# Layer 3 of a four-layer graph network: one pair of windowed-sum matmuls per turn in two column groups, in place of one matmul per batch

## The chip, the core and the metric

The kernel runs on one core of a Trainium2 chip. The metric is device time in microseconds, the median of three executions. A trace of one further execution is what the rows below come from.

The engines that matter here: TensorE (PE in the rows; PEld is its load of stationary operands) multiplies into PSUM, VectorE (DVE) and ScalarE (ACT) work between PSUM and SBUF, GpSimd (POOL) issues indirect DMAs, SyncE (SP) issues plain DMAs. Each engine runs its own stream of instructions in order, and streams meet only in semaphores.

## What is computed

3125 nodes with 16 features, 103125 edges sorted by destination, four layers. Each layer takes the source row of every edge, forms a message, and sums the messages by destination node. The third layer (index 2 in the code) has one 16x16 matrix for each of 8 edge types:

```python
A = edge_emb[edge_type].reshape(-1, MSG_DIM, HID_DIM)      # 8 types
msg = jnp.einsum('emh,eh->em', A, features[edge_src])
m = jax.ops.segment_sum(msg, edge_dst, num_segments=n_nodes)
# then a gated update of the features from m, and a layer norm
```

The first layer weighs messages by an edge weight, the second takes a mean, the fourth has 90 types and a score for each edge. Each is followed by a residual and a layer norm. All is fp32.

## The kernel before

**Tiling.** The edges lie in 806 tiles of 128 (one edge per partition), 13 tiles to a batch, 62 batches, two batches (q = 0 and 1, in two sets of buffers) to a turn, 31 turns. Since edges are sorted by destination, a batch touches nodes in a window of 128, whose start is fixed by the batch (`STEP1`, `STEP2`). In a tile, an edge's destination is one of `W` = 8 slots, so a batch has 104 slots, and a slot belongs to one node of the window.

**Source rows.** Of the 13 tiles of a batch 4 (q = 0) or 5 (q = 1) are gathered by GpSimd's indirect DMAs (`gather`, L584). The other 9 or 8 are picked by TensorE: 15 matmuls of 128x128 by 128x80 a tile against one-hots in SBUF (`pick`, L1441), which SyncE loads from DRAM (`load_half`, L466), each half when the picks that read that buffer last are done. VectorE masks and folds what was picked (L1044, L1052).

**A batch of layer 3 on its way** (layer 3 is `layer == 2` in the code). ScalarE waits for the gather, copies the row numbers for the gather two batches on (`fill`, L640) and with VectorE splits the rows into three bf16 parts (L689, L1081, L691, L1090). TensorE's `scatter` (L1472) sums each tile's edges by type and slot into PSUM, 13 matmuls. ScalarE copies that out (`take_slots`, L650), TensorE's `mix_types` (L1486) multiplies by the 8 type matrices in four column groups of 32, ScalarE copies (`take_mixed`, L659), `turn_slots` (L1498) folds the four groups and lays the slots on partitions, ScalarE copies the 104x16 result into `slots[:, q]` (`take_turned`, L667). Then `add_slots` (L1409) multiplies it by `win[:, q]`, the 104x128 one-hot of slot by node that VectorE makes (`make_window`, L953): 16 features x 128 nodes, into one PSUM bank (`WINDOW_BANK`). VectorE adds these to `spread` at the window's columns (`add_window`, L960). An fp32 matmul shows in the trace as two passes.

**The order of the work.** It is written out by hand in `body` of each engine's `picking`. TensorE in body b picks the first half of batch b+2, mixes b-1, picks the second half of b+2, turns b-1, scatters b, and adds b-1. So each engine works on several batches at once, VectorE and ScalarE in body b two batches ahead of TensorE's scatter. The steady part is a loop of 29 turns (`Fori`, L1539 on TensorE) with two bodies in it, q = 0 and q = 1, between two batches ahead and two behind; the end of an iteration lies right behind the add of body q = 1.

**The waits of the add.** It waits for `turned_out` (the copy L667 of the batch that was turned just before, while the scatter runs), for `win_ready`, and for `window_taken` (the bank is free). Those that wait on its semaphore `window_ready` are VectorE's `add_window` and `make_window` (the buffer `win[:, q]` is free) and ScalarE's `take_slots` and `take_turned`.

**The end of the layer.** When all windows are added, `collect` turns `spread` (16 partitions x 3200 columns, a 128-column piece at a time, L1418) into PSUM and VectorE copies it into `agg` (L989). The other layers have three bf16 parts side by side there and add them up with L992.

Of the kernel before, what the change touches and what calls it, by code (L numbers as in the profile page):

```python
# [61 lines left out]
SLOT_BANK = {0: 6, 1: 6, 2: 4, 3: 6}  # L62
TURN_BANK, WINDOW_BANK = 6, 7
TURN_AT = {2: 128, 3: 256}

COL_GROUPS, GROUP_COLS = 4, 32
HALF = 5
# [34 lines left out]
def gnn_kernel(nc, a, tables, out):  # L102
# [4 lines left out]
    with ExitStack() as ctx:  # L107
# [720 lines left out]
        def _(dve):  # L828
# [114 lines left out]
            def near_link(ins):  # L943
                near.mark(ins)
                dve.wait_ge(near.sem, near.value())
# [10 lines left out]
            def add_window(layer, b, q, turn):  # L956

                dve.wait_ge(window_ready[layer], b + 3)
                at, c = bass.ds(turn * STEP2 + q * STEP1, P), OUT_COLS[layer]
                V.tensor_tensor(spread[0:c, at], spread[0:c, at], psum[0:c, WINDOW_BANK, 0:P],  # L960
                                ALU.add).then_inc(window_taken[layer], 1)

            def make_onehots(b, q):
# [8 lines left out]

            def collect(layer):

                c = OUT_COLS[layer]
                dve.wait_ge(window_taken[layer], BATCHES + 1)
                dve.sem_inc(spread_ready, 1)
                if layer == 0:
                    for q in range(2):
                        dve.wait_ge(lookup_saved[q], 16 * TURNS)  # L980
                    dve.wait_ge(iota_done, 3)
                    make_onehots(0, 0)
                dve.wait_ge(sums_ready, layer + 1)

                def by_bank(t):
                    return t.rearrange("p (b h) d -> p b h d", b=5)

                back = turned(c)
                near_link(V.tensor_copy(by_bank(agg[:]), back[:, :, :, 0:D]))  # L989
                if layer < 2:  # L990
                    for k in range(1, PARTS):
                        near_link(V.tensor_tensor(by_bank(agg[:]), by_bank(agg[:]), back[:, :, :, k * D:(k + 1) * D], ALU.add))  # L992
                if layer == 1:
                    near_link(V.tensor_copy(inv_count[:].rearrange("p (b h) -> p b h", b=5), back[:, :, :, c - 1]))
                if layer == 3:
                    near_link(V.tensor_copy(by_bank(agg2[:]), back[:, :, :, D:2 * D]))
                dve.sem_inc(sums_taken, 1)

            def picking(layer):
# [31 lines left out]
                def body(b, q, turn, following, before):  # L1031
# [40 lines left out]
                    if layer == 2:  # L1072
# [10 lines left out]
                        if before >= 2:  # L1083
                            make_window(layer, b - 2, q)
                        between()
                        if before >= 3:
                            add_window(layer, b - 3, 1 - q, turn - 2 + q)
                    if layer < 3:
                        dve.wait_ge(part2_ready[layer], b + 1)
                        V.tensor_tensor(par[:, :, 2, :], rest[:], par[:, :, 1, :], ALU.subtract).then_inc(moving_ready[layer], 1)  # L1090
# [39 lines left out]
                for q in range(2):  # L1130
                    body(BATCHES - 2 + q, q, TURNS - 1, False, 4)
                make_window(layer, BATCHES - 2, 0)
                add_window(layer, BATCHES - 3, 1, TURNS - 2)
                make_window(layer, BATCHES - 1, 1)
                for q in range(2):
# [218 lines left out]
        def _(pe):  # L1354
# [25 lines left out]
            def far_layer(layer):  # L1380
                c = FAR_COLS[layer]

                for b in range(FAR_BANKS[layer]):
                    nc.tensor.matmul(psum[:, b, :], zeros[:, 0:P], zeros[:], start=True, stop=False)
                with pe.Fori(0, TILES) as i:
# [14 lines left out]
            def add_slots(layer, b, q):  # L1400
# [4 lines left out]
                else:  # L1405
# [3 lines left out]
                nc.tensor.matmul(psum[0:c, WINDOW_BANK, 0:P], slots[:, q, 0:c], win[:, q, :],  # L1409
                                 start=True, stop=True).then_inc(window_ready[layer], 1)  # L1410

            def collect(layer):

                c = OUT_COLS[layer]
                pe.wait_ge(spread_ready, layer + 1)
                for h in range(HI):
                    piece = spread[0:c, MARGIN + h * P:MARGIN + (h + 1) * P]
# [3 lines left out]
            def picking(layer):  # L1421
# [84 lines left out]
                def body(b, q, turn, following, before):  # L1506
# [13 lines left out]
                    if layer >= 2:  # L1520
                        if layer == 2 and before:
                            turn_slots(b - 1, 1 - q)
                        scatter(b, q)
                        if before:
                            add_slots(layer, b - 1, 1 - q)
                    else:
                        if before:
# [17 lines left out]
                    mix_types(BATCHES - 1)  # L1545
                if layer >= 2:
                    turn_slots(BATCHES - 1, 1)
                add_slots(layer, BATCHES - 1, 1)
                collect(layer)

            def counting():
# [195 lines left out]
```

## Time and profile before

| | us |
|---|---|
| median of 3 runs | 1649.54 (1648.11 to 1651.2) |
| the profiled execution | 1654.37 |
| its span, first to last instruction | 1652.5 |
| layer 3, first pick to the end of its last copy out of PSUM | about 668 to 1075 of the span |
| TensorE busy over the span | 1492.0 (90%) |
| VectorE, ScalarE, GpSimd busy | 1294.4, 472.4, 906.7 |

Rows give the start in the span and a duration. Durations of matmuls overlap, since they are pipelined, so what an operation costs TensorE is read from the distance between starts. "x2" is the count of merged records, and the brackets say how long the engine had been idle and what ended that.

### The profile page before, as it was taken

How to read it: one execution, taken by the hardware profiler on the slowest of the kernel's cores; microseconds unless marked ns; L12 is line 12 of the kernel's file. 1: busy time of each engine (PE TensorE's matmuls, PEld its weight loads, DVE VectorE, ACT ScalarE, POOL GpSimd, SP SyncE). 2: the span in 40 equal slices, each digit the busy share in tenths (PEclk: the TensorE clock that was granted, in tenths of full speed). 3: DMA queues.
4: the chain of work that ended last, by engine and by line, in shares of the span. 5: the costliest groups of instructions: out<-in, count | busy, mean ns of one | idle time of the engine just before them, and what ended most of it. 6: DMA issues, size and time to landing. Idle time of an engine off the chain costs nothing.

```text
span 1652.5 us, 76759 instructions
## 1 busy us (share of the span) xinstructions
PE 1492.0 (90%) x32002; PEld 1320.4 (80%) x32002; DVE 1294.4 (78%) x2307; ACT 472.4 (29%) x1305; POOL 906.7 (55%) x910
## 2 busy tenths in 40 slices
PE   3899999999888887999999999857899999999995
PEld 3889989998755656899989999723788888888884
DVE  8689989998799996465655566455799999999997
ACT  0122222222388883133333333333111111111111
POOL 1466666776000000677777777400777777777772
PEclk9999999999699997899999999855999999999997
DMA  5889989998100005777777777349556556565651
GB/s 145 308 302 321 314 286 320 320 324 280 37 0 0 0 0 67 197 234 218 232 211 221 227 228 224 104 177 365 175 175 197 182 183 198 175 204 175 202 179 42
DMA packets 206505, 320.23 MB, mean 194 GB/s; under 512 B 44801, under 2 KB 186369, under 8 KB 198273
## 3 DMA queue, kind: packets, MB, share of 16 engines
q1 hardware_dynamic: 176086, 311.87, 56.5%
q0 software_dynamic: 28768, 7.61, 4.8%
q8 instruction: 29, 0.48, 0.1%
q10 hardware_dynamic: 1610, 0.18, 0.1%
q14 instruction: 12, 0.09, 0.0%
HBM read 207.46 MB, written 112.12 MB: 193 GB/s over the span
## 4 chain that ended last, share of the span: by engine, by line
PE 45%; DMA 19%; DVE 16%; issue 11%; POOL 5%; ACT 2%; SPq 1%; DVEq 1%; POOLq 0%; ACTq 0%
PE psum L1441 30%; DMA rows<-rows,row_ring 10%; DVE room L968 7%; POOL rows L584 5%; DMA wide_room<-edge_codes 4%; PE psum L1454 4%; PE psum L1409 2%; DMA rows<-attr 2%; PE psum L1474 1%; PE psum L1682 1%; PE psum L1469 1%; DMA room<-edge_codes 1%; DVE msg L1111 1%; DMA rows<-in_x,row_ring 1%; PE psum L1486 1%
## 5 line engine op out<-in xcount | busy, mean ns | idle before, releaser
L584 POOL DMA_INDIRECT rows<-rows,row_ring x651 | 653.2, 1003 | 557.1 <-issue 532.3
L1441 PE MATMUL psum<-xparts,room 128*128 128x80 bf16 x22785 | 870.4, 203 | 18.9 <-DVE masked L1044 5.6
L1441 PEld LDWEIGHTS psum<-xparts,room 128*128 128x128 bf16 x22785 | 839.9, 101 | 46.5 <-issue 41.2
L584 POOL DMA_INDIRECT rows<-in_x,row_ring x248 | 245.6, 990 | 163.2 <-issue 92.8
L1044 DVE TENSOR_TENSOR masked<-psum,in_group 128x720 f32<-128x720 f32 (+2 forms) x186 | 155.4, 835 | 127.6 <-PE psum L1441 117.7
L968 DVE TENSOR_TENSOR room<-catT,src_codes 128x1792 bf16<-128x1792 f16 x124 | 161.9, 1345 | 8.8 <-issue 8.0
L722 ACT CAST room<-psum 128x1000 bf16<-128x1000 f32 x186 | 157.8, 888 | 36.3 <-PE psum L1564 36.1
L1023 DVE TENSOR_SCALAR room<-room,block_code 128x1152 bf16<-128x1152 f16 x310 | 160.4, 521 | 7.1 <-DMA room<-edge_codes 6.2
L1454 PE MATMUL psum<-wrel_parts,wide_room 90*128 90x256 bf16 x1302 | 152.9, 273 | 0.0
L1454 PEld LDWEIGHTS psum<-wrel_parts,wide_room 90*128 90x128 bf16 x1302 | 122.3, 98 | 25.2 <-issue 11.7
L1564 PE MATMUL psum<-room 128*128 128x200 bf16 x806 | 105.5, 257 | 37.4 <-ACT room L722 25.9
L1105 DVE TENSOR_TENSOR band_room<-psum,source_x 128x1792 f32<-128x1792 f32 x62 | 124.4, 2006 | 1.7 <-PE psum L1454 1.6
L1111 DVE TENSOR_REDUCE msg<-band_room 128x112 f32<-128x1792 f32 x62 | 124.3, 2005 | 0.1
L1564 PEld LDWEIGHTS psum<-room 128*128 128x128 bf16 x806 | 62.2, 99 | 67.7 <-ACT room L722 64.9
L676 ACT COPY msg<-rows 128x96 f32<-128x96 f32 x62 | 16.9, 272 | 347.4 <-DMA rows<-rows,row_ring 347.4
L1409 PE MATMUL psum<-win,slots 104*48 104x128 f32 (+3 forms) x496 | 102.4, 289 | 11.1 <-DVE spread L960 9.7
L1052 DVE TENSOR_REDUCE rows<-masked 128x144 f32<-128x720 f32 x124 | 109.0, 879 | 2.2
L640 ACT CAST row_ring<-row_number 128x4 int32 (+5 forms) x186 | 35.9, 194 | 186.7 <-DMA rows<-rows,row_ring 128.2
L1081 DVE TENSOR_TENSOR rest<-rows,parts 128x208 f32<-128x208 f32 x62 | 23.3, 376 | 77.3 <-ACT parts L689 74.0
L960 DVE TENSOR_TENSOR spread<-spread,psum 49x128 f32 (+6 forms) x248 | 67.5, 272 | 17.9 <-PE psum L1409 17.7
L953 DVE TENSOR_SCALAR win<-count,slot_code 104x128 f32<-104x128 f16 x248 | 71.4, 288 | 0.0
L1075 DVE TENSOR_TENSOR wide_room<-count,typed_slot 128x832 bf16<-128x832 f16 x62 | 62.9, 1014 | 0.0
(190 smaller groups left out, 1328.8 us busy)
## 6 DMA issues: line engine op xcount, KB each, us to landing
pick_one_hots<-room SPq DMA_DIRECT2D x62, 1440.0 KB
room<-pick_one_hots SPq DMA_DIRECT2D x62, 1120.0 KB
room<-pick_one_hots SPq DMA_DIRECT2D x62, 800.0 KB
room<-pick_one_hots SPq DMA_DIRECT2D x31, 640.0 KB
rows<-attr SPq DMA_DIRECT2D x25, 765.0 KB, 8.2
room<-edge_codes SPq DMA_DIRECT2D x62, 288.0 KB
room<-pick_one_hots SPq DMA_DIRECT2D x31, 480.0 KB
wide_room<-edge_codes SPq DMA_DIRECT2D x62, 224.0 KB
```

Of the source, the lines that this page charges most:

```text
L584: nc.gpsimd.indirect_dma_start(rows[:, q, t, 0:width], None, table_of(layer), bass.IndirectOffsetOnAxis(row_ring[:, q, t:t + 1], 0)).then_ ...
L722: nc.scalar.copy(tall[:, q, 0:HI * SLOTS].rearrange("p (h t w) -> p t h w", h=HI, w=W)[:, lo:hi], gang_sums((q + k) % 2, hi - lo).rearrang ...
L968: last = V.tensor_tensor(edge_onehot[:, q, :, lo:hi, :], count_twice[:, 0:hi - lo, :].unsqueeze(1).to_broadcast(shape), code.unsqueeze(2). ...
L1023: last = V.tensor_scalar(lookup[:, q, k, 0:n * P], code_all[:, q, 0:n * P], block_code[:, k:k + 1], None, ALU.is_equal)
L1044: V.tensor_tensor(mask.rearrange("p (t d a) -> p t d a", t=n, a=GROUPS), picked_rows(layer, q).rearrange("p t (d a) -> p t d a", a=GROUPS) ...
L1052: V.tensor_reduce(row, mask.rearrange("p (t d a) -> p t d a", t=n, a=GROUPS), AX.X, ALU.add).then_inc(reduced[layer], 1)
L1105: V.tensor_tensor(prod.rearrange("p (t o i) -> p t o i", t=n, o=D), mats.rearrange("p (t o i) -> p t o i", t=n, o=D), source.unsqueeze(2). ...
L1111: V.tensor_reduce(msg[:, q, first:T, :], prod.rearrange("p (t o i) -> p t o i", t=n, o=D), AX.X, ALU.add)
L1409: nc.tensor.matmul(psum[0:c, WINDOW_BANK, 0:P], slots[:, q, 0:c], win[:, q, :], start=True, stop=True).then_inc(window_ready[layer], 1)
L1441: last = nc.tensor.matmul(picked_rows(layer, q)[:, t, :], one_hots[:, q, j, t * P:(t + 1) * P], xparts[:, j, k, :], start=j == 0 and k == ...
L1454: last = nc.tensor.matmul(matrices[:, t * D * D:(t + 1) * D * D], type_lookup[0:RELS, q, t * P:(t + 1) * P], type_parts[:, k, :], start=k ...
L1564: last = nc.tensor.matmul(gang_sums((q + k) % 2, hi - lo)[:, t - lo, :], edge_onehot[:, q, t // 2, 0:P, t % 2], edge_onehot[:, q, t // 2, ...
```

## The change

It touches layer 3 alone. TensorE's body q = 1 no longer adds. Body q = 0 adds the two batches before it, b-2 and b-1, by `add_two`: two matmuls of the same size as before, the one of q = 0 into PSUM partitions 0 to 15, the one of q = 1 into partitions 32 to 47 of the same bank, so that they lie in two column groups of the array. VectorE takes both windows in its body q = 0, each into its own partitions of `spread` (0 to 15 and 32 to 47), and none in body q = 1. `collect` then turns 48 partitions and not 16, and one more VectorE operation adds the two halves. The wait on `cat_ready` is in the branch for inputs whose edges don't fit the windows, which does not run here.

```diff
+SIDE = 32
@@ add_window
-                at, c = bass.ds(turn * STEP2 + q * STEP1, P), OUT_COLS[layer]
-                V.tensor_tensor(spread[0:c, at], spread[0:c, at], psum[0:c, WINDOW_BANK, 0:P],
+                at, lo = bass.ds(turn * STEP2 + q * STEP1, P), SIDE * q if layer == 2 else 0
+                hi = lo + OUT_COLS[layer]
+                V.tensor_tensor(spread[lo:hi, at], spread[lo:hi, at], psum[lo:hi, WINDOW_BANK, 0:P],
                                 ALU.add).then_inc(window_taken[layer], 1)
@@ collect (VectorE)
-                c = OUT_COLS[layer]
+                c = OUT_COLS[layer] if layer != 2 else SIDE + D
...
                 near_link(V.tensor_copy(by_bank(agg[:]), back[:, :, :, 0:D]))
+                if layer == 2:
+                    near_link(V.tensor_tensor(by_bank(agg[:]), by_bank(agg[:]), back[:, :, :, SIDE:SIDE + D], ALU.add))
@@ body of picking (VectorE), layer 2
-                        if before >= 3:
-                            add_window(layer, b - 3, 1 - q, turn - 2 + q)
+                        if before >= 4 and q == 0:
+                            add_window(layer, b - 4, 0, turn - 2)
+                            add_window(layer, b - 3, 1, turn - 2)
@@ end of picking (VectorE)
                 make_window(layer, BATCHES - 2, 0)
+                if layer == 2:
+                    add_window(layer, BATCHES - 4, 0, TURNS - 2)
                 add_window(layer, BATCHES - 3, 1, TURNS - 2)
@@ TensorE
+            def add_two(b):
+
+                pe.wait_ge(turned_out[2], b + 3)
+                pe.wait_ge(win_ready[2], b + 2)
+                pe.wait_ge(window_taken[2], b + 1)
+                for q in range(2):
+                    nc.tensor.matmul(psum[SIDE * q:SIDE * q + D, WINDOW_BANK, 0:P], slots[:, q, 0:D], win[:, q, :],
+                                     start=True, stop=True).then_inc(window_ready[2], 1)
@@ body of picking (TensorE)
                         scatter(b, q)
-                        if before:
+                        if layer == 2 and before and q == 0:
+                            add_two(b - 2)
+                        if layer == 3 and before:
                             add_slots(layer, b - 1, 1 - q)
@@ end of picking (TensorE)
-                add_slots(layer, BATCHES - 1, 1)
+                if layer == 2:
+                    add_two(BATCHES - 2)
+                else:
+                    add_slots(layer, BATCHES - 1, 1)
```

TensorE, the loop of layer 3, from the scatter of body q = 0 to the end of the iteration; before (L1472 is the scatter, L1409 the add, L1441 the picks, L1486 mixes, L1498 turns):

```order
L1472 MATMUL psum<-wide_room,parts 48x64 x12
L1409 MATMUL psum<-win,slots 16x128 [waits window_taken2,win_ready2,turned_out2]
L1435 REGISTER_ALU
L1441 MATMUL psum<-xparts,room 128x80 [waits half_loaded0_1,picked_taken2]
...
L1498 MATMUL psum<-fold,slots_mixed 104x16 [waits mixed_out,turned_out2,slots_out2]
L1472 MATMUL psum<-wide_room,parts 48x64 [waits slots_out2,moving_ready2]
L1472 MATMUL psum<-wide_room,parts 48x64 x12
L1409 MATMUL psum<-win,slots 16x128 [waits window_taken2,win_ready2,turned_out2]
L1539 REGISTER_ALU
L1539 COMPARE_AND_BRANCH
```

The same place in the changed kernel (scatter L1491, add L1428, picks L1460, turn L1517, end of the loop L1560):

```order
L1491 MATMUL psum<-wide_room,parts 48x64 x12
L1426 REGISTER_ALU [waits win_ready2,turned_out2]
L1428 MATMUL psum<-win,slots 16x128 [waits window_taken2]
L1428 MATMUL psum<-win,slots 16x128
L1454 REGISTER_ALU
L1460 MATMUL psum<-xparts,room 128x80 [waits half_loaded0_1,picked_taken2]
...
L1517 MATMUL psum<-fold,slots_mixed 104x16 [waits mixed_out,turned_out2,slots_out2]
L1491 MATMUL psum<-wide_room,parts 48x64 [waits slots_out2,moving_ready2]
L1491 MATMUL psum<-wide_room,parts 48x64 x12
L1560 REGISTER_ALU
L1560 COMPARE_AND_BRANCH
```

The add ahead of the branch, with its wait for `turned_out`, is gone, and both adds stand behind the scatter of body q = 0, where the wait now sits on a register instruction.

VectorE, the last instructions of body q = 0 and of body q = 1 in the same loop, before (L1081 is the second split, L953 the window's one-hot, L960 the add to `spread`, L1090 the third split):

```order
L1081 TENSOR_TENSOR rest<-rows,parts 128x208 [waits part1_ready2,reduced2,gathered2_0]
...
L953 TENSOR_SCALAR win<-count,slot_code 104x128
L960 ISA [waits window_ready2]
L960 TENSOR_TENSOR spread<-spread,psum 16x128
L1090 TENSOR_TENSOR parts<-rest,parts 128x13x16 [waits part2_ready2]
...
L1081 TENSOR_TENSOR rest<-rows,parts 128x208 [waits part1_ready2,reduced2,gathered2_1]
L953 ISA [waits window_ready2]
L953 TENSOR_SCALAR win<-count,slot_code 104x128
L960 ISA [waits window_ready2]
L960 TENSOR_TENSOR spread<-spread,psum 16x128
L1090 TENSOR_TENSOR parts<-rest,parts 128x13x16 [waits part2_ready2]
```

and in the changed kernel (L1086, L955, L963, L1096):

```order
L1086 TENSOR_TENSOR rest<-rows,parts 128x208 [waits part1_ready2,reduced2,gathered2_0]
...
L955 TENSOR_SCALAR win<-count,slot_code 104x128
L963 ISA [waits window_ready2]
L963 TENSOR_TENSOR spread<-spread,psum 16x128
L963 ISA [waits window_ready2]
L963 TENSOR_TENSOR spread<-spread,psum 16x128
L1096 TENSOR_TENSOR parts<-rest,parts 128x13x16 [waits part2_ready2]
...
L1086 TENSOR_TENSOR rest<-rows,parts 128x208 [waits part1_ready2,reduced2,gathered2_1]
L955 ISA [waits window_ready2]
L955 TENSOR_SCALAR win<-count,slot_code 104x128
L1096 TENSOR_TENSOR parts<-rest,parts 128x13x16 [waits part2_ready2]
```

The add of body q = 1 has moved into body q = 0, behind that body's own.

## Rows read from the trace of the kernel before

**Rows 1.** The page: busy time of TensorE, and its granted clock in slices.

```profile
PE 1492.0 (90%) x32002; PEld 1320.4 (80%) x32002; DVE 1294.4 (78%) x2307; ACT 472.4 (29%) x1305; POOL 906.7 (55%) x910
PEclk9999999999699997899999999855999999999997
```

**Rows 2.** Busy time of each engine in layer 3's steady part.

```profile
690.00:1060.00 370.00, 365.52 (x9311) 333.44 (x9309) 219.92 (x407) 117.78 (x348) 283.60 (x262) 1.00 0.74 218
```

**Rows 3.** Who waited for whom, 690 to 1060 us: total, times, longest.

```profile
PE psum L1498 <- ACT slots_mixed L659: 2.7, 3, 1.8
DVE masked L1044 <- PE psum L1441: 75.6, 51, 2.1
ACT row_ring L640 <- DMA rows<-rows,row_ring: 107.8, 57, 5.2
SPq L466 <- PE psum L1441: 268.4, 112, 5.1
```

**Rows 4.** Timeline of TensorE, one turn of layer 3: start, duration, operation.

```profile
901.43 0.56 PE L1472 MATMUL psum<-wide_room,parts 128*48 128x64 bf16 x13
901.92 0.39 PE L1409 MATMUL psum<-win,slots 104*16 104x128 f32 x2
902.24 2.86 PE L1441 MATMUL psum<-xparts,room 128*128 128x80 bf16 x75
905.03 0.56 PE L1486 MATMUL psum<-wide_room,emb 48*32 48x104 f32 x16
905.52 1.79 PE L1441 MATMUL psum<-xparts,room 128*128 128x80 bf16 x45
907.14 0.33 PE L1498 MATMUL psum<-fold,slots_mixed 128*104 128x16 f32 x2
907.40 0.56 PE L1472 MATMUL psum<-wide_room,parts 128*48 128x64 bf16 x13
907.89 0.39 PE L1409 MATMUL psum<-win,slots 104*16 104x128 f32 x2
908.35 2.86 PE L1441 MATMUL psum<-xparts,room 128*128 128x80 bf16 x75
...
914.87 2.86 PE L1441 MATMUL psum<-xparts,room 128*128 128x80 bf16 x75
```

**Rows 5.** Timeline of TensorE in layer 1, scatter and next pick, both bodies.

```profile
201.38 0.50 PE L1469 MATMUL psum<-parts,band_room 128*128 128x48 bf16 x13
201.72 5.00 PE L1441 MATMUL psum<-xparts,room 128*128 128x80 bf16 x135
...
207.00 0.50 PE L1469 MATMUL psum<-parts,band_room 128*128 128x48 bf16 x13
207.34 5.00 PE L1441 MATMUL psum<-xparts,room 128*128 128x80 bf16 x135
```

**Rows 6.** Groups of instructions by line and form, 690 to 1058 us.

```profile
L584 POOL DMA_INDIRECT rows<-rows,row_ring x261 | 282.7, 1083 | 85.4 <-issue 73.8 <-DVE rest L1081 6.4 <-ACT row_ring L640 5.2
L1409 PE MATMUL psum<-win,slots 104*16 104x128 f32 x116 | 22.8, 278 | 0.0
```

**Rows 7.** Timeline of ScalarE: fills that follow landed gathers, and the mixed copy.

```profile
699.71 0.19 ACT L640 CAST row_ring<-row_number 128x4 int32 x1 [2.20 <-DMA rows<-rows,row_ring]
...
711.48 0.19 ACT L640 CAST row_ring<-row_number 128x4 int32 x1 [1.31 <-DMA rows<-rows,row_ring]
...
904.10 0.19 ACT L640 CAST row_ring<-row_number 128x4 int32 x1 [1.24 <-DMA rows<-rows,row_ring]
905.66 0.24 ACT L659 COPY slots_mixed<-psum 128x104 f32<-128x104 f32 x1 [0.19 <-PE psum L1486]
...
916.77 0.19 ACT L640 CAST row_ring<-row_number 128x4 int32 x1 [1.28 <-DMA rows<-rows,row_ring]
```

**Rows 8.** Timeline of the layer's end.

```profile
1071.34 0.28 DVE L960 TENSOR_TENSOR spread<-spread,psum 16x128 f32<-16x128 f32 x1 [2.94 <-PE psum L1409]
...
1074.62 0.58 DVE L989 COPY agg<-psum 128x400 f32<-128x400 f32 x1 [3.00 <-PE psum L1418]
1075.53 0.57 DVE L1309 COPY cat<-agg 128x400 f32<-128x400 f32 x1 [0.34 <-DVE agg L989]
```

**Rows 9.** VectorE's addition of a further part in `collect`, layers 1 and 2.

```profile
L992 DVE TENSOR_TENSOR agg<-agg,psum 128x400 f32<-128x400 f32 x4 | 2.3, 571 | 0.1
```

More of the change, by code:

```diff
@@ L1381, in far_layer @@
                 c = FAR_COLS[layer]
+                if layer == 2:
+                    pe.wait_ge(cat_ready, 3)
                 for b in range(FAR_BANKS[layer]):
@@ L1410, in add_slots @@
                                  start=True, stop=True).then_inc(window_ready[layer], 1)
+            def add_two(b):
[5 more added lines that the diff above has]
+                                     start=True, stop=True).then_inc(window_ready[2], 1)
             def collect(layer):
-                c = OUT_COLS[layer]
+                c = OUT_COLS[layer] if layer != 2 else SIDE + D
                 pe.wait_ge(spread_ready, layer + 1)
@@ L1547, in picking @@
                     turn_slots(BATCHES - 1, 1)
-                add_slots(layer, BATCHES - 1, 1)
+                if layer == 2:
+                    add_two(BATCHES - 2)
+                else:
+                    add_slots(layer, BATCHES - 1, 1)
                 collect(layer)
```

## The prediction

> **What bounds the kernel now.** I read the page first, for the engine that is busiest, then the busy time of the stretch that the change touches, then who waits for whom there, and last the timeline of one turn. TensorE is busy 90% of the span [rows 1]. In layer 3's steady part, 690 to 1060 us, it is busy 365.5 of 370 us at full granted clock, with VectorE at 219.9 and ScalarE at 117.8 [rows 2]. TensorE waited there for others 2.7 us in all, three times; VectorE waited 75.6 us for TensorE's picks, and SyncE's loads of one-hots waited 268.4 us for them [rows 3]. So in this layer what TensorE does between two picks is time, nearly one for one, and VectorE's and ScalarE's part is not.
>
> One turn of TensorE lasts 914.87 - 902.24 = 12.63 us [rows 4]. In body q = 0 the add starts at 901.92 and the next pick at 902.24: 0.32 us. In body q = 1 the add starts at 907.89 and the next pick at 908.35: 0.46 us. The same two passes take 0.14 us more there, where the loop ends behind the add. Those 0.46 us are what the change aims at.
>
> **Body q = 1: the add goes.** What comes behind the scatter is then the pick. The scatter's 13 matmuls take 0.49 us from their start to the add's start [rows 4], and that holds some switch from one shape of the array to another; the pick is also of another shape than the scatter. I let the pick start where the add started, which is a saving of 0.46 us. This asks that the end of the loop cost nothing when no add stands ahead of it. In layer 1 a scatter stands last in the body: from its start to the next pick are 201.72 - 201.38 = 0.34 us in one body and 207.34 - 207.00 = 0.34 in the other [rows 5], and one of the two holds the end of the loop, so there it is hidden. My reading of layer 3's 0.14 us is that the add waits for a copy of ScalarE that is made while the scatter runs, so that the instructions of the loop's end (a register operation, a branch, the next wait) start late. In the changed order nothing with a late wait stands there; the turn's wait is for the mixed copy, done at 905.66 + 0.24 = 905.90 [rows 7], 1.2 us before the turn starts at 907.14 [rows 4]. The lower bound of the saving is 0.46 - 0.14 = 0.32, if the loop's end stays exposed. I take 0.46, since layer 1 has the same shape without the cost.
>
> How often: picks follow body 1, 3, ... 57, that is 29 times (the last two batches pick nothing, since all are picked). 29 x 0.46 = **13.3 us saved**; bound 29 x 0.32 = 9.3.
>
> **Body q = 0: one add becomes two in two column groups**, 30 times. The nearest row for matmuls in different column groups is the mix: 16 passes of 104 columns in four groups, 905.52 - 905.03 = 0.49 us from its start to the next pick's [rows 4], or 31 ns a pass. A lone add's two passes lie 0.39 - 0.28 = 0.11 us apart [rows 4, 6]. Passes of 104 columns one behind the other would be some 0.09 each, 16 of them 1.4 us; four abreast they are 4 x 0.09 = 0.36, and with 0.1 for the switch that is the row. So groups run abreast, both passes of them, and the second add costs next to nothing. Its price lies between 0 and two whole passes, 0.22. I take 0.01, as in the mix: 30 x 0.01 = **0.3 us added**; bound 30 x 0.22 = 6.6. The mix has 48 rows where the add has 104, which is why I keep the upper end.
>
> The 0.32 us from add to pick are two passes at 0.11 and some 0.1 more. The Trainium skill, TensorEngine Tiling (Array Packing), section Tiling Modes, says that changing the mode of the array, and not just the tile, drains TensorE. By that rule the pair stays in one mode and pays one switch where two batches paid two, but the switch from scatter to pick in body q = 1 remains. The trace agrees with its 0.1. The Trainium skill, TensorE: Matmul & The Clock Gate, section "The cost: per-tile semaphore tail", says that increments at the end of tiles that run together come one after the other, about 26 ns each. Both adds increment here, so by that page 30 x 0.026 = 0.8 us would be added, as an estimate; the sum would be 0.8 smaller. No row shows it.
>
> **The adds' waits.** The pair waits for what the second of the two adds waited for before, at the same place: the copy of the batch turned just before. Queued behind it on TensorE is the next pick, as before. It also waits on a register instruction now, ahead of the two matmuls, where the wait was on the matmul. That instruction falls in the scatter's 0.49 us and I cost it at nothing; were it exposed, it would be 0.1, or 3 us. The first of the two adds is one batch late. Who waits for it: ScalarE's copy after an even scatter, which now needs the first add done and so starts some 0.3 us later. It started at about 902.0, takes 0.85, and the mix that reads it starts at 905.03 [rows 4]: about 2 us of cover. VectorE takes both windows in its body q = 0 (0.28 each [rows 8]) and is then 0.28 late once a turn, in front of a wait for picks that averages 75.6 / 51 = 1.5 us [rows 3]. Nothing of it reaches TensorE.
>
> **The layer's end**, once, all on the path. The last two windows are now added one behind the other: + 0.28 [rows 8], and about 0.04 for the wait between. 25 transposes of 48 partitions for 16: the same count, so about 0.05 by the tail of the last one. One more addition out of PSUM: 0.57 [rows 9] and a wait of 0.04, in the gap that now lies between the copy and its reader [rows 8]. Together **1.0 us added**. Bounds 0.8 and 1.3.
>
> **Sum.** -13.3 + 0.3 + 1.0 = -12.0 us. The profiled execution is 1654.37 with its span at 1652.5, so it would be 1642.4. The median lies 4.83 below that execution and I move it by the same amount: 1649.54 - 12.0 = 1637.5. I keep 0.5 of the gain back for what follows and say 1638.0.
>
> **What is late next.** The gather. ScalarE waits for it in 57 of 58 batches, 107.8 us [rows 3], and then fills the numbers for the gather two batches on, so gather, landing, fill, gather is a loop of its own with a period of one turn. GpSimd issues 9 gathers a turn, 261 in 368 us with 282.7 busy and 85.4 idle [rows 6]; without the excess in some of them that is 1.25 each, 11.25 us a turn. Late in the layer the fills come 916.77 - 904.10 = 12.67 apart, TensorE's own pace. Early in it they came 711.48 - 699.71 = 11.77 apart [rows 7] while TensorE's pace was the same. So this loop can run faster than the 12.63 - 0.45 = 12.18 that TensorE would need, but with only 0.4 us to spare. It is also covered: the mixed copy follows the fill on ScalarE, and is done about 1.2 us before the turn needs it. When a gather lands late, TensorE stalls a little (2.7 us in the layer now) and the loop catches up more slowly than before.
>
> **The rivals.**
>
> A, the gather loop takes over. It holds the turn at about 12.4 and half of the gain is lost: 29 x 0.23 = 6.7, less 1.0, gives 1643.8. For it: the small distance between 12.18 and 11.77, and the packed DMA engines (busy share 0.74 [rows 2]). Against it: 11.77 was seen, and the fills now keep the pace of TensorE, which a loop with a pace of its own would not do. 14%.
>
> B, the two adds run one behind the other, in one or both passes: 3.3 to 6.6 us lost, 1641 to 1644.5. Against it: the mix. 8%.
>
> C, the loop's end stays exposed in body q = 1: 29 x 0.14 = 4.1 lost, 1642. Against it: layer 1. 8%.
>
> D, slower. The faster picks ask for one-hots earlier (the loads wait for picks [rows 3]), more of that traffic lies on top of each gather, and gathers land later than now. It decides if the landing grows so that the gather loop takes over 12.63 + 0.03 (the 1.0 at the end over 31 turns) and more; at 12.9 a turn it would be 31 x 0.27 + 1 = 9.4 slower, 1659. For it: 107.8 us of waits for landings. Against it: the bytes of a turn are the same, and less than 4% more per us can hardly lengthen a landing by that. 4%.
>
> E, nothing to be seen: A in full, with the gather loop at 12.6, 1650. 4%. That the change does not do what it says I exclude by the order, where the add in body q = 1 is gone.
>
> **The numbers.** The forecast itself, 1636 to 1640.5, has 62%. A, B, C take 30%, D 4%, E 4%. A range of 1634.5 to 1645.5 holds the forecast, B, C and nearly all of A. About 0.2%, 3.3 us, is what a measurement of this kernel can tell from no change: faster by more than that 0.91, within it 0.05, slower 0.04.
>
> **What the changed profile would show.** In layer 3's timeline of TensorE, from the scatter of body q = 1 to the next pick 0.49 to 0.52 us, not 0.63 (rival C) or 0.95. In body q = 0, four passes of the add and 0.33 from its start to the pick; 0.45 or 0.55 would be rival B. A turn of 12.17 to 12.2; fills on ScalarE that distance apart; TensorE's waits for L659's counterpart under 4 us. If these waits are 5 to 10 us, it is rival A. At the end, an addition of 0.57 us after the copy, and two additions to `spread` back to back. The prediction is wrong at its root if a turn is shorter and the layer is not, which would put the loss into stalls.

## The result: 9 us faster, and the trace of the changed kernel

Five runs of the changed kernel have a median of 1641.51 us (1638.28 to 1644.98), five of the kernel before 1650.58: a ratio of 0.9946, interval 0.9933 to 0.996. The forecast was 1638.0 in a range of 1634.5 to 1645.5. A second set of six runs, at 1643.17 beside 1652.11 for the kernel before, gave 0.9942 (0.992 to 0.9964).

The profiled execution's span is 1641.7 us, 10.8 below the span before. The first line is the page's busy times (they answer to [rows 1]); the second is the stretch 690 to 1048 us of layer 3, with the same columns as [rows 2]; the third is TensorE's waits on other engines, 690 to 1040 us, as in [rows 3].

```profile
PE 1482.3 (90%) x32002; PEld 1319.8 (80%) x32002; DVE 1296.2 (79%) x2308; ACT 472.7 (29%) x1305; POOL 895.4 (55%) x910
...
690.00:1048.00 358.00, 355.38 (x9321) 331.77 (x9318) 223.84 (x408) 117.81 (x348) 272.62 (x262) 1.00 0.75 225
...
PE psum L1517 <- ACT slots_mixed L661: 1.8, 3, 0.9
```

TensorE is still the engine that sets the pace of layer 3, and it waits there as little as before. What has changed is in the timeline of one turn, which answers to [rows 4] (L1460 are the picks, L1505 the mix, L1517 the turn, L1491 the scatter, L1428 the two adds):

```profile
901.27 2.86 PE L1460 MATMUL psum<-xparts,room 128*128 128x80 bf16 x75
...
906.97 0.56 PE L1491 MATMUL psum<-wide_room,parts 128*48 128x64 bf16 x13
907.46 0.40 PE L1428 MATMUL psum<-win,slots 104*16 104x128 f32 x4
907.80 2.86 PE L1460 MATMUL psum<-xparts,room 128*128 128x80 bf16 x75
...
912.96 0.56 PE L1491 MATMUL psum<-wide_room,parts 128*48 128x64 bf16 x13
913.45 0.75 PE L1460 MATMUL psum<-xparts,room 128*128 128x80 bf16 x16
```

A turn is 913.45 - 901.27 = 12.18 us, where it was 12.63. In body q = 1 the pick follows 0.49 us behind the scatter's start, where it was 0.95. In body q = 0 four passes of the add stand where two stood, and the pick follows 907.80 - 907.46 = 0.34 us behind, where it was 0.32: the second add costs 10 to 20 ns (the median over 28 turns is 0.34 here and 0.33 when the kernel was profiled again).

The layer's end, VectorE. It answers to [rows 8]:

```profile
1059.62 0.59 DVE L963 TENSOR_TENSOR spread<-spread,psum 16x128 f32<-16x128 f32 x2 [6.49 <-PE psum L1428]
1063.26 0.57 DVE L992 COPY agg<-psum 128x400 f32<-128x400 f32 x1 [3.05 <-PE psum L1437]
1063.87 0.57 DVE L994 TENSOR_TENSOR agg<-agg,psum 128x400 f32<-128x400 f32 x1
1064.78 0.57 DVE L1317 COPY cat<-agg 128x400 f32<-128x400 f32 x1 [0.34 <-DVE agg L994]
```

Two additions to `spread` take 0.59 and not 0.28, and the join L994, the addition of the two halves, is new. From the copy L992 to its reader L1317 it is now 1.52 us; it was 0.91.

Where the time of layer 3 went, from the starts of its operations in the timelines. "Steady" is from the third scatter to the 59th, 28 turns; the steady turn is the median of these. The layer's first pick is at 661.80 us in the kernel before, not at the 668 of the table of its profile. "First transpose" is the first operation of `collect`.

| profile | steady turn | layer start to third scatter | steady | 59th scatter to first transpose | first transpose to layer 4 |
|---|---|---|---|---|---|
| before | 12.63 | 34.3 | 356.9 | 18.8 | 77.2 |
| old (kernel before, again) | 12.58 | 36.0 | 354.2 | 18.7 | 76.9 |
| after | 12.18 | 36.1 | 343.8 | 19.4 | 77.4 |
| again (changed kernel, again) | 12.18 | 35.6 | 343.2 | 19.0 | 77.5 |

The steady part is 12.0 us shorter in the mean of two against two. The last two columns are each about 0.4 longer. The layer's start varies as much between two profiles of the kernel before (34.3 and 36.0) as between the kernels.

### The profile page after: what moved, and what is told of

It is laid out like the page before. It is cut to its first block, busy times and chain, and to the rows that moved or that the text cites. A ratio compares the mean times of both kernels' runs of the same rounds, so it can differ in the third digit from the quotient of the medians.

```text
span 1641.7 us, 76758 instructions
## 1 busy us (share of the span) xinstructions
PE 1482.3 (90%) x32002; PEld 1319.8 (80%) x32002; DVE 1296.2 (79%) x2308; ACT 472.7 (29%) x1305; POOL 895.4 (55%) x910
## 4 chain that ended last, share of the span: by engine, by line
PE 48%; DMA 18%; DVE 16%; issue 10%; POOL 2%; ACT 2%; SPq 1%; DVEq 1%; ACTq 0%; POOLq 0%
PE psum L1460 33%; DMA rows<-rows,row_ring 11%; DVE room L971 7%; DMA wide_room<-edge_codes 3%; PE psum L1473 3%; POOL rows L586 2%; DMA rows<-attr 2%; PE psum L1419 2%; DVE msg L1117 2%; PE psum L1488 1%; PE psum L1493 1%; PE psum L1491 1%; PE psum L1505 1%; PE psum L1706 1%; DMA rows<-in_x,row_ring 1%
## 5 line engine op out<-in xcount | busy, mean ns | idle before, releaser
L586 POOL DMA_INDIRECT rows<-rows,row_ring x651 | 644.0, 989 | 556.3 <-issue 533.2
L1460 PE MATMUL psum<-xparts,room 128*128 128x80 bf16 x22785 | 873.6, 203 | 15.4 <-DVE masked L1049 6.1
L1460 PEld LDWEIGHTS psum<-xparts,room 128*128 128x128 bf16 x22785 | 843.2, 101 | 36.3 <-issue 29.4
L724 ACT CAST room<-psum 128x1000 bf16<-128x1000 f32 x186 | 158.0, 889 | 36.1 <-PE psum L1588 35.9
L1419 PE MATMUL psum<-win,slots 104*48 104x128 f32 (+2 forms) x372 | 77.5, 291 | 10.0 <-DVE spread L963 8.9
L963 DVE TENSOR_TENSOR spread<-spread,psum 49x128 f32 (+6 forms) x248 | 67.4, 272 | 17.3 <-PE psum L1419 9.8
L1086 DVE TENSOR_TENSOR rest<-rows,parts 128x208 f32<-128x208 f32 x62 | 23.3, 376 | 67.2 <-ACT parts L691 65.9
L955 DVE TENSOR_SCALAR win<-count,slot_code 104x128 f32<-104x128 f16 x248 | 70.3, 283 | 1.5 <-PE psum L1428 1.4
```

The source lines that it names most:

```text
L586: nc.gpsimd.indirect_dma_start(rows[:, q, t, 0:width], None, table_of(layer), bass.IndirectOffsetOnAxis(row_ring[:, q, t:t + 1], 0)).then_ ...
L724: nc.scalar.copy(tall[:, q, 0:HI * SLOTS].rearrange("p (h t w) -> p t h w", h=HI, w=W)[:, lo:hi], gang_sums((q + k) % 2, hi - lo).rearrang ...
L1460: last = nc.tensor.matmul(picked_rows(layer, q)[:, t, :], one_hots[:, q, j, t * P:(t + 1) * P], xparts[:, j, k, :], start=j == 0 and k == ...
```

## Experiments

Each kernel was timed beside runs of the kernel before on the same chip, and its ratio is to those.

**The changed kernel again, and the kernel before again.** No edit; the table above has their numbers.

> The changed kernel once more, beside the others, to see its spread and the first batches of layer 3. If the 1.8 us that layer 3's first three batches took longer than in the kernel before come from the change, they come again; if they are the chance of when gathers land, the start to the third scatter lies anywhere between 34 and 37 us.

> The kernel before once more with a profile, to see how its start of layer 3 (start to third scatter 34.3 us) and its slow turns (one of 15.2 us) vary: if by chance, the start lies anywhere from 33 to 38 us as it did in the five kernels with the change, and the steady turn is 12.63 again.

The start to the third scatter was 35.6 and 36.0 us, and in the other kernels below it lay between 33.1 and 38.3, so the 1.8 us that the first two profiles differed by there is not the change. The slow turns in the middle of the layer come in all profiles of both kernels: the kernel before has three of 12.9 to 13.1 in a row there when profiled again, where the first had one of 15.2 with two of 12.9 and 13.1 behind it, and the changed kernel has three of 12.8 to 13.4. Outside of them the second profile of the kernel before has more turns of 12.58 than of 12.63: there the pick of body q = 1 starts 0.42 us behind the add and not 0.46. So the steady turn of the kernel before is 12.58 to 12.63, and the change wins 0.40 to 0.45 us a turn.

**The late wait alone.** To the changed kernel, at the end of body q = 1 on TensorE:

```diff
                             add_two(b - 2)
+                        if layer == 2 and q == 1:
+                            pe.wait_ge(turned_out[2], b + 1)
```

> The changed kernel with one thing put back: at the end of body q = 1 of layer 3 TensorE waits for the copy of the batch just turned, with no matmul behind that wait. Theory (the late wait alone was the cost): the wait is released about 0.33 us after the scatter's start, the end of the loop and the next wait take 0.6 more, so scatter to next pick is 0.9 to 0.95 us where the changed kernel has 0.49, a turn is 12.6 us and nearly all of the gain, 12 us, is gone. Rival (the add's two passes and the switch of the array's shape were the cost): the wait adds 0.14 us a turn at most, a turn is 12.2 to 12.3 and the kernel loses 0 to 4 us.

TensorE, the end of body q = 1, then ScalarE's copy that the wait is for, then what the profile says of TensorE's waits from 700 to 1050 us:

```profile
911.43 0.56 PE L1491 MATMUL psum<-wide_room,parts 128*48 128x64 bf16 x13
912.51 2.85 PE L1460 MATMUL psum<-xparts,room 128*128 128x80 bf16 x75 [0.51 <-DVE masked L1049]
...
911.54 0.17 ACT L669 COPY slots<-psum 104x16 f32<-104x16 f32 x1 [1.61 <-PE psum L1517]
...
PE psum L1460 <- DVE masked L1049: 14.0, 27, 0.6
```

Scatter to pick is 1.08 us, where it is 0.49 without the wait: 0.59 for one wait with no work behind it, more than the theory's 0.41 to 0.46. The turn is 12.75, longer than in the kernel before, and the kernel is at 1658.98 us against 1652.11 for the kernel before (ratio 1.0037, 1.0018 to 1.0056) and 1643.17 for the changed one. The copy is over at 911.71, and TensorE starts 0.8 us later. The profile puts the idle time down to VectorE's mask, which is in the list of waits of that first pick; in the changed kernel the same mask runs from 913.05 to 913.87 us, and that pick starts in the middle of it, at 913.45, with no such idle. The time between is the end of the loop. These are TensorE's own records for the loop's line, first in this kernel (911.4 to 912.6 us), then in the changed one (912 to 913.5 us, its scatter starting at 912.96):

```profile
L1562 PEldq ALU_OP  x1: 32/32/32, 911.7 to 911.7; - x1
L1562 PEldq COMPARE_BRANCH  x1: 207/207/207, 911.8 to 911.8; - x1
L1562 PEldq FUSED_REGOPS  x1: 50/50/50, 912.1 to 912.1; - x1
...
L1560 PEldq ALU_OP  x1: 32/32/32, 912.6 to 912.6; - x1
L1560 PEldq COMPARE_BRANCH  x1: 207/207/207, 912.7 to 912.7; - x1
L1560 PEldq FUSED_REGOPS  x1: 50/50/50, 913.0 to 913.0; - x1
```

With the wait, the branch starts 0.4 us behind the scatter's start; without it, it starts 0.3 us ahead of the scatter, and is over before the scatter starts. In the kernel before it stood at 907.8, 0.4 us behind a scatter at 907.40. From there the two kernels with the late wait run nearly alike up to the load of the pick's first weights. Late_wait first, then the kernel before:

```profile
912.32 0.47 PEld L1460 LDWEIGHTS psum<-xparts,room 128*128 128x128 bf16 x7 [0.44 <-issue]
...
908.35 0.22 PEld L1441 LDWEIGHTS psum<-xparts,room 128*128 128x128 bf16 x5 [0.34 <-issue]
```

The load starts 912.32 - 911.43 = 0.89 us behind the scatter in the one and 908.35 - 907.40 = 0.95 in the other. But in the kernel before the first matmul of the pick starts with it, at 908.35, and in late_wait, where TensorE had been idle, only at 912.51, 0.19 us later.

**An add with no wait.** To the changed kernel, behind the scatter of body q = 1:

```diff
+                        if layer == 2 and q == 1:
+                            nc.tensor.matmul(psum[64:64 + D, WINDOW_BANK, 0:P], ident[0:SLOTS, 0:D], ident[0:SLOTS, :],
+                                             start=True, stop=True)
```

> The changed kernel with a matmul of the add's size put back behind the scatter of body q = 1 in layer 3, on constants and into unused partitions, with no wait at all: what an add costs TensorE when nothing is late. Theory (passes and the switch of shape cost 0.33, as in body q = 0, and the loop's end hides): scatter to next pick 0.81 to 0.83 us where the changed kernel has 0.49, a turn of 12.50. With the late wait alone at 12.75 and both together at 12.63 (the kernel before) that means the two lie over each other and do not add. Rival (the passes cost nothing much, all of the 0.46 was the late wait): 12.2 to 12.3.

```profile
907.00 0.56 PE L1491 MATMUL psum<-wide_room,parts 128*48 128x64 bf16 x13
907.49 0.39 PE L1546 MATMUL psum<-ident 104*16 104x128 f32 x2
907.82 2.86 PE L1460 MATMUL psum<-xparts,room 128*128 128x80 bf16 x75
```

Scatter to pick 0.82 us, the turn 12.50, both as expected (one run, 1654.01 us). So an add costs TensorE 0.33 us by itself, the late wait costs 0.59 by itself, and in the kernel before, where the add's passes ran in the shadow of the end of the loop, both together cost 0.46. They don't add. That the wait alone costs more than wait and add is, by the rows of late_wait, the 0.19 us between the load of the weights and the first matmul, which the kernel before does not have. In late_wait the wait is on the loop's register operation and in the kernel before it was on the matmul; the branch starts 0.4 us behind the scatter in both.

**The wait made early, without pairing.** To the kernel before: the add at the end of body q = 1 stands in the next body, behind the first half of the picks.

```diff
                             pick(b + 2, q, turn + 1, 0, HALF)
+                        if before and q == 0:
+                            add_slots(layer, b - 2, 0)
...
                         scatter(b, q)
-                        if before:
+                        if before and (layer == 3 or q == 0):
                             add_slots(layer, b - 1, 1 - q)
```

> The kernel before with one thing moved: the add that stood at the end of body q = 1 of layer 3 stands in the next body, between the first half of the picks and the mix, where what it waits for is long there. No column groups, no pairing. Theory (of the 0.46 us, 0.14 were the late wait): scatter to pick is 0.49 in body q = 1, picks to mix 0.45 where they were 0.13, a turn of 12.48 to 12.50: 4 us faster than before. Rival (the late wait was all): a turn of 12.2, 12 us faster.

```profile
902.74 0.56 PE L1472 MATMUL psum<-wide_room,parts 128*48 128x64 bf16 x13
903.24 2.86 PE L1441 MATMUL psum<-xparts,room 128*128 128x80 bf16 x75
906.03 0.39 PE L1409 MATMUL psum<-win,slots 104*16 104x128 f32 x2
906.35 0.56 PE L1486 MATMUL psum<-wide_room,emb 48*32 48x104 f32 x16
```

The turn is 12.50 us and the ratio to the kernel before 0.9968 (0.9954 to 0.9982), 1650.16 us against 1655.55 or 5 us, with nothing paired or removed. The add costs 906.35 - 906.03 = 0.32 there, and the pick follows the scatter at once. So of the 0.45 us a turn that the change wins, 0.13 were the late wait and 0.32 the passes and the switch of the array's shape. Against the turns of 12.58 the late wait's part is 0.08.

**One column group.** To the changed kernel: both adds into partitions 0 to 15, in two halves of the bank's columns, and no join.

```diff
-                    nc.tensor.matmul(psum[SIDE * q:SIDE * q + D, WINDOW_BANK, 0:P], slots[:, q, 0:D], win[:, q, :],
+                    nc.tensor.matmul(psum[0:D, WINDOW_BANK, P * q:P * q + P], slots[:, q, 0:D], win[:, q, :],
```

> The changed kernel with both adds in the same column group (partitions 0 to 15, two halves of the bank's columns), so that no halves have to be joined; the adds to the sums are ordered by semaphores. Theory (different column groups run abreast, the same one does not): two more passes of 0.11 us, a turn of 12.40 to 12.42 and not 12.18, 6.6 us more in all, less 0.7 for the join that is gone: 5 to 6.5 us slower than the changed kernel and some 4 faster than the kernel before. Rival (passes overlap in any case): turn 12.18 to 12.22, 0 to 1 us faster than the changed kernel.

```profile
908.52 0.56 PE L1491 MATMUL psum<-wide_room,parts 128*48 128x64 bf16 x13
909.01 0.61 PE L1428 MATMUL psum<-win,slots 104*16 104x128 f32 x4
909.56 2.86 PE L1460 MATMUL psum<-xparts,room 128*128 128x80 bf16 x75
```

The same four passes take 0.55 us to the next pick and not 0.34, the turn is 12.39, and the kernel is at 1649.78 us against 1643.17 for the changed one beside it. The column groups are worth 0.21 us a turn, 6 us over the layer. In the profile the steady part is only 346.9 us, 3.1 to 3.7 above the changed kernel's, since none of its turns is a slow one (12.38 to 12.40 throughout); there are none in late_wait and free_add either. Without the column groups the change gives a ratio of 0.9983 (0.9966 to 0.9999).

**Picks without a third of their work.** In layer 3, the picks leave out the third bf16 part of the features:

```diff
-                            for k in range(PARTS):
+                            n_parts = 2 if layer == 2 else PARTS
+                            for k in range(n_parts):
```

> The changed kernel with the picks of layer 3 made from two of the three bf16 parts of the features, so a third of TensorE's picks is left out and TensorE would need about 9.1 us a turn: this lays bare the loop of gather, landing, fill, gather. Theory (that loop's own pace is that seen early in the layer): a turn of 11.6 to 11.9 us, TensorE waiting some 2.7 us in each, so the changed kernel had 0.3 to 0.6 us to spare. Rival (the loop only followed TensorE, and GpSimd's issue of 9 gathers is the floor): 11.25 to 11.45 us with GpSimd nearly without a gap. Second rival (the landing grows with traffic and its pace is that of before): 12.2 or more, no shorter than in the changed kernel.

Busy time from 700 to 1040 us, and waits in that stretch:

```profile
700.00:1040.00 340.00, 282.34 (x6527) 253.57 (x6528) 213.56 (x389) 110.56 (x334) 250.85 (x251) 0.92 0.78 230
...
PE psum L1518 <- ACT slots_mixed L661: 58.3, 34, 4.4
ACT row_ring L642 <- DMA rows<-rows,row_ring: 120.3, 50, 5.7
```

This kernel has one run, 1643.18 us. TensorE waits 58.3 us of 340 for ScalarE's copy, and that stands behind the wait for gathers. The 28 turns took 344.4 us, 12.30 in the mean, with single turns from 10.6 to 13.9. In the changed kernel they took 343.8 and 343.2, 12.27 in the mean. So with a third of the picks gone, the layer is no faster: neither the theory's pace held nor the first rival's, but the second rival's, 12.2 or more, did. The gather loop's mean pace is that of the changed kernel, give or take 0.05. The 11.77 us early in the layer [rows 7] was a quick turn, of which two_parts has several, and not its mean pace. Nor are the 12.30 a floor: the changed kernel ran its last 15 turns at 12.18 each, and TensorE waited for ScalarE 1.8 us in all. This kernel also asks for its one-hots at other times, and its granted clock is 0.92 in that stretch, so how the loop would run under picks just a little shorter was not measured. That the landings grow with traffic, the second rival's reason, is not shown.

**A leaner end.** To the changed kernel: the join writes where the next step reads, and ScalarE's copy after the scatter no longer waits for the add.

```diff
-                    near_link(V.tensor_tensor(by_bank(agg[:]), by_bank(agg[:]), back[:, :, :, SIDE:SIDE + D], ALU.add))
+                    near_link(V.tensor_tensor(by_bank(cat[:, :, D:2 * D]), by_bank(agg[:]), back[:, :, :, SIDE:SIDE + D], ALU.add))
...
-            link(V.tensor_copy(cat[:, :, D:2 * D], agg[:]))
...
-                    act.wait_ge(window_ready[layer], b + 1)
+                    if layer != 2:
+                        act.wait_ge(window_ready[layer], b + 1)
```

> The changed kernel with two things: the join of the halves writes where the next step reads (one copy of 0.57 us and its gap of 0.3 fall away), and ScalarE's copy after the scatter of layer 3 no longer waits for the windows' matmul, which it does not need. Theory: 0.9 us at the join, and in the last batches, where ScalarE's copy is on the path, 0.4 us more: 1.3 us faster than the changed kernel, the steady turn unchanged at 12.18. Rival (the wait costs in the steady part too): more than 3 us. Rival (the last batches are bound elsewhere): 0.9.

```profile
1062.24 0.57 DVE L993 COPY agg<-psum 128x400 f32<-128x400 f32 x1 [3.05 <-PE psum L1439]
1062.85 0.57 DVE L995 TENSOR_TENSOR cat<-agg,psum 128x400 f32<-128x400 f32 x1
1063.87 0.24 DVE L1324 COPY src_codes<-score_w 128x90 f32<-128x90 f32 x1 [0.45 <-DVE cat L995]
```

From the join to the next operation (L1322 in the changed kernel, 1065.50) it is 1063.87 - 1062.85 = 1.02 us and was 1065.50 - 1063.87 = 1.63: 0.6 saved and not 0.9, since 0.45 us of gap are left. From the 59th scatter to the first transpose it was 18.6 us against 19.4 and 19.0, as the 0.4 of the expectation asks. The ratio to the kernel before is 0.9935 (0.9914 to 0.9956), which can't be told from the changed kernel's 0.9942 to 0.9946. The profile shows layer 4 starting 78.2 us after the first transpose, 0.7 to 0.8 later than in the changed kernel, though the join's 0.6 lies in this stretch. The tables that are written to DRAM there took it back: from the second group of 128x128 transposes (L1376 in the changed kernel) to layer 4 it was 55.7 us, and 54.2 to 54.7 in the nine profiles without this edit, with VectorE waiting 12.3 us for those writes and not the changed kernel's 10.5 and 10.6. The other kernel with the edit, the next one, has 55.2 and 11.9, so it may not be chance. The cause is open.

**The same change in layer 1.** To lean_end: the adds of layer 1 paired in the same way, 48 features each in two column groups of 64, VectorE taking both windows in body q = 0, and the final transposes made multiplications by a 112x48 matrix that joins the halves.

```diff
+SIDES = {0: 64, 2: 32}
...
-                        if before:
-                            add_slots(layer, b - 1, 1 - q)
+                        if before and q == 0:
+                            add_two(layer, b - 2)
                         scatter(b, q)
...
+                    if layer == 0:
+                        piece = spread[0:64 + c, MARGIN + h * P:MARGIN + (h + 1) * P]
+                        last = nc.tensor.matmul(turned(c)[:, h // 5, h % 5, :], piece, join[0:64 + c, :], start=True, stop=True)
+                        continue
```

> The kernel lean_end with the same pairing in layer 1: the windowed sums of two batches in two column groups of 64 (48 features each), joined by the matrix of the final turn. Theory (layer 1 is bound by TensorE, whose turn is 11.24 us): the add in body q = 1 goes (pick to scatter over it 0.48 us, without it 0.04), a turn of 10.8, 29 x 0.44 = 12.8 us less, 2.5 to 3 us more at the layer's end: 10 us faster than lean_end. Rival (DMA engines, 0.90 busy in layer 1 at 308 GB/s, and VectorE at 0.88 of the time, take over): the turn stays above 11.1, and the kernel is 0 to 3 us slower than lean_end for its longer end.

Waits in layer 1, 60 to 415 us, and TensorE's timeline in a turn and at the layer's end:

```profile
PE psum L1471 <- DVE room L1032: 25.3, 25, 4.5
DVE room L1032 <- DMA room<-edge_codes: 24.6, 25, 3.9
...
203.31 5.00 PE L1471 MATMUL psum<-xparts,room 128*128 128x80 bf16 x135
208.14 0.49 PE L1499 MATMUL psum<-parts,band_room 128*128 128x48 bf16 x13
209.44 3.76 PE L1471 MATMUL psum<-xparts,room 128*128 128x80 bf16 x100 [0.81 <-DVE room L1032]
...
432.51 10.90 PE L1445 MATMUL psum<-join,spread 112*128 112x48 f32 x50 [0.79 <-DVEq L984]
```

The add of body q = 1 is gone as meant, and its time turned into a wait: picks for one-hots that VectorE makes from codes, and the codes for a DMA. In lean_end the same two waits are these:

```profile
PE psum L1462 <- DVE room L1029: 4.1, 1, 4.1
DVE room L1029 <- DMA room<-edge_codes: 5.5, 7, 3.7
```

The turn with the pairs is 11.48 us in the median, longer than the 11.24 of lean_end and of the kernels before and after the change, and from the third scatter to the 59th it is 335.0 us against 326.1 in lean_end. The join by multiplication takes 10.9 us where the transposes took 2.9. The kernel is at 1655.07 against 1642.0 for lean_end, no faster than the kernel before (1.001, 0.9997 to 1.0023). The rival held, and by more than it said: layer 1 had no room for a faster TensorE, and loses 9 us there beside the 8 us of its end, of which its last batches and layer 2 give back some 3. The DMA engines are 0.90 busy in layer 1 of the kernel before and VectorE is at 0.88 of the time; which of the two it is, and why the pace falls below the old one, was not taken apart.

## Why the prediction was right, and where it was not

**Body q = 1, 0.46 us.** Right in size and in its parts. The pick starts 0.49 us behind the scatter, where the add had started, and the loop's end costs nothing. The 0.14 us that I read as a late wait are the 0.13 that early_add won. The turn that I read was one of the dearer ones: over the 28 turns, add to pick is 0.44 us in the mean, and 0.43 when the kernel was profiled again, which makes the saving 0.5 to 1.0 us smaller than 29 x 0.46. What I had not seen is how dear such a wait is once no work lies over it: 0.59 us.

**Body q = 0, 0.01 us for the second add.** Right: 0.01 to 0.02. The mix, with 48 rows, was a fair row for 104 rows, and one_group shows what the other end of the range would have cost, 0.21. The wait on a register instruction costs nothing that can be seen beside it: the first add still starts 0.49 us behind the scatter. The increments of both adds are within that 0.01 to 0.02 a turn too. The Trainium skill, TensorE: Matmul & The Clock Gate, section "The cost: per-tile semaphore tail", gives about 26 ns for each increment, from which I had estimated 0.8 us in all; the traces show less for pass, increment and all.

**The layer's end, 1.0 us.** The join and its gap are 0.6 and the second addition and its wait 0.3, as summed. I costed at nothing that ScalarE's copy after an even scatter now waits for the first add, because the mix has 2 us of cover. That holds in the loop, but the last batches have no picks to cover it. ScalarE, the copy after the 61st scatter, changed kernel and then the kernel before:

```profile
1052.08 0.85 ACT L652 COPY wide_room<-psum 48x832 f32<-48x832 f32 x1 [1.08 <-PE psum L1428]
...
1063.81 0.84 ACT L650 COPY wide_room<-psum 48x832 f32<-48x832 f32 x1 [0.65 <-PE psum L1472]
```

It waits 1.08 us, for the add, and not 0.65, for the scatter: 0.4 us on the path that the sum lacks. In these two rows the scatter took 0.72 and 0.89 us, where it takes 0.56 in the loop. In two profiles in which it still took 0.56, the copy waited 0.69 us in the changed kernel profiled again and 0.32 us in lean_end, which has no such wait: 0.4 us again. The failed step is "nothing of it reaches TensorE" as a statement on the whole layer; it was read from a steady turn.

**The sum, -12.0.** The steady part gives -12.0 in the means of two profiles each (28 x 0.45 = 12.6 was summed), the tail and the end +0.9, in all about -11. The profiled execution moved by 10.8. The medians moved by 9.1 and 8.9, with intervals of some 2 us and more to either side. The 2 us between are no longer than the intervals reach, and I can't place them. With them the median, 1641.51, lies outside of the 1636 to 1640.5 to which I gave 62%, and close to the 1642 of rival C. That C did not come is told by the timeline alone, not by the time. The changed kernel's runs spread over 6.7 us and those of the kernel before, beside them, over 3.1, but in the second set that was 5.1 against 10.

**What is late next.** Here the reading was wrong, though the forecast did not fall with it. I took one quick turn of the gather loop for its pace and said that 0.4 us were to spare. two_parts shows a mean pace of 12.30 us with TensorE far from bound, and the changed kernel runs at 12.27. By these means the change has brought TensorE down to where the gather loop is, and rival A may have been nearer than its 14%. It did not come: TensorE's waits for ScalarE's copy are 1.8 us, where I had named 5 to 10 as its sign. As far as that one run tells, a further cut of the same kind in this layer has little to win.

**The other rivals.** B (passes one behind the other), C (the loop's end stays exposed) and D (gathers land later and the turn grows) did not come. C's price was read from a loop's end that the add's passes lay over. Late_wait shows one with nothing over it, though behind a late wait that the changed kernel does not have: it costs 0.59 a turn and not 0.14, and that kernel is slower than before. So the side on which I saw the danger was D, and the mechanism that turned the sign in an experiment was of C's kind. What C itself would have cost was not measured.

## What to carry to other kernels

A wait that can only end while the work ahead of it runs looks free; but what stands behind it on the engine, above all the end of a loop, then starts late. Put such waits where their event is long past, and not ahead of a branch: here that alone was worth 5 us. Pairing small matmuls in two column groups made the second one all but free here (10 to 20 ns), and is worth its join only where TensorE is what the stage waits for: the pairing in layer 1, where the DMA engines were 0.90 busy, cost 13 us, its dearer join of 8 us included. To learn how much an engine may still be cut, take the other loops' pace with that engine relieved, as a mean over many turns, and not from one quick turn; and look beside it at the longest run of turns that the kernel itself keeps.

## What the hardware showed that I had not expected

- One wait on a semaphore in front of a loop's branch, ending 0.3 us behind the start of 13 short matmuls, held back the next matmul by 0.59 us, more than wait and add together in the kernel before (0.46). The loop's end took nearly the same time in both; the rest is 0.19 us between the load of the weights and the first matmul on the idle TensorE.
- The fp32 multiplication of 112x128 by 112x48, 50 passes in a row, took 218 ns a pass, where a transpose of 48x128 took 116 ns and one pass. The granted clock was 0.50 of full in both, from 432.5 to 443.4 us in layer1_too and from 424.8 to 427.7 in lean_end, so the clock is not the cause. Joining by multiplication cost 8 us there, and the addition on VectorE in layer 3 0.6.
- The profile named VectorE's mask for the idle time of the pick in late_wait. It was another wait of the same instruction; the branch and the register operations ahead of it had taken the time.
